# Two images instead of four in each group of scans and depthwise convolution

## The chip, the cores and the metric

The kernel runs on one core of one Trainium2 chip. The metric is the device time of one execution in microseconds (us). TensorE multiplies matrices, VectorE runs the scans and most elementwise work, ScalarE the activations, GpSimd (POOL) and SyncE (SP) issue transfers. The core has 16 DMA engines that carry all transfers.

## The reference

The input x has the shape (16, 32, 256, 256): 16 images of 32 channels. Four layers follow one another, each adding to x a function of its group normalisation `_gn(x)`:

```python
x = x + _L0_conv_ref(_gn(x), ...)   # spectral: rfft2, 32x32 modes mixed, inverse
x = x + _L1_conv_ref(_gn(x), ...)   # four directional scans, 1x1 convolution, ReLU
x = x + _L2_conv_ref(_gn(x), ...)   # depthwise 3x3 with kernels made from the image's means
x = x + _L3_conv_ref(_gn(x), ...)   # pooled gate, 1x1 convolution, 7x7 spatial attention
```

A scan of layer 1 along one axis is `out[i] = relu(w[i-1] * out[i-1] + x[i])`, with gates w that are the same for all images and channels: `w_up, w_down, w_left, w_right = sigmoid(weights)`, each of 256 by 256. The results of the four directions are concatenated, multiplied by `conv_w`, and pass a ReLU. Layer 2 pools each image to its channel means, makes a 3x3 kernel for each channel of the image with two small matrix products, and convolves; so the convolution of an image can start only when the image has left layer 1 and its statistics are complete. Layer 3 needs the statistics of layer 2's result.

## The kernel before

The program is a row of phases. Each phase allocates its own tiles and semaphores and ends with a barrier of all engines. The order in `program` is: setup; the spectral layer in three phases; `vertical_phase`, which runs the up and down scans of all images and stores their mixed sums to `pb` in memory; then the part that the change touches; then `gate_attention_phase`.

The part in question walks over the 16 images in groups of GI = 4. For each group, `scan_depthwise_phase` (L849) runs the horizontal scans of the group (left and right), adds `pb`, mixes, applies the ReLU, adds the result to x1 and stores x2. Beside it, in the same phase, it runs the depthwise convolution of the group before (`before` in `program`, `dw` in the phase) and stores y. The first group has no group before it, so its phase has no convolution. After each scan phase come two short phases: `stats_from_quarters` (the group's statistics) and `kernels_phase` (its 3x3 kernels; 18 matrix products and a few loads). After the last group, `depthwise_phase` (L1221) convolves this last group alone. A stage, below, is one scan phase; a boundary is all that lies between the last addition of one and the first scan of the next.

An image is a set of 32 channels by 256 rows; a tile has 128 partitions, for 32 channels and 4 quarters of rows (or column blocks). A step n of the phase works on image `b0 + n % GI` and chunk `n // GI` of eight rows of each quarter; there are NK = 8 chunks, so STEPS = GI * 8. The gates depend on the chunk alone and not on the image, so one load of a chunk's gates (`load_gates`, L892, eight transfers of 256 KB) serves GI steps:

```python
for n in range(STEPS):
    if n + 2 < STEPS:
        load_x(n + 2)
    if n % GI == 0 and n // GI + 1 < NK:
        load_gates(n // GI + 1)
    if dw is not None and n + 1 < STEPS:
        load_rows(n + 1)
    if n + 1 < STEPS:
        load_pb(n + 1)
```

This is SP's queue, issued in this order. The gate tile has two slots; `load_gates(k)` first waits for the scans of chunk k - 2. `load_x` (L901) has four slots. `load_rows` (L919) brings the ten rows of x2 for the convolution into `sd_tile`, which has one slot, and waits for the convolution of the step before (`conved`). `load_pb` (L907) has one slot too. GpSimd's queue issues the stores of x2 (L947) and y (L952).

VectorE's order in a step is: scan forward (L1030, and L1034 for the clamp), `add` of the step before (L1041), scan backward. One `add` is run per step. TensorE's loop body is:

```python
backward(n - 1)
taps(n, 0, EARLY, False)     # first 2 of 9 taps, wait for sd_tile
turn(n - 1)                  # transposes back; VectorE's add(n - 1) waits for it
taps(n, EARLY, TAPS, False)
forward(n, False)
```

so `turn` stands behind the first taps, and the taps (L1144) wait for `sd_tile`. ScalarE normalises (L973), applies the ReLU (L980), unloads the convolution (L998, L1001) and counts the sums for the statistics (L987, L990). `scan_depthwise_phase` unrolls STEPS on all engines but TensorE.

Of the kernel before, what the change touches and what calls it, by code (L numbers as in the profile page):

```python
# [831 lines left out]
                                       t["w_dir"], t["w_neg"], 2).then_inc(mixed, 1)  # L832


GI = 4
RC = 8
CE = RC * W
NK = QR // RC
STEPS = GI * NK
RD = 8  # L840
# [8 lines left out]
def scan_depthwise_phase(nc, top, tag, b0, x1, pb, gates, io, norm, x2, mv2, dw):  # L849
# [6 lines left out]
    with Phase(nc) as mem:  # L856
# [6 lines left out]
        w_pos, w_neg, eye = sb("w_pos", [P, 2, C]), sb("w_neg", [P, 2, C]), sb("eye", [P, C])  # L863
        bias, neg = sb("bias", [P, 1]), sb("neg", [P, GI])
        sums, total, square = sb("sums", [P, GI, 2, NK]), sb("total", [P, GI, 2]), sb("square", [P, GI])
        ps = mem.enter_context(nc.psum_tensor(tag + "ps", [P, Q, 512], F32))
        if dw is not None:
            tile, out = sb("tile", [P, RD + 2, PITCH]), sb("out", [P, 2, Q, 512])
            diag = sb("diag", [P, TAPS, C])
            sums_d, total_d, square_d = sb("sums_d", [P, GI, 2, NK]), sb("total_d", [P, GI, 2]), sb("square_d", [P, GI])  # L870
            ps_d = mem.enter_context(nc.psum_tensor(tag + "ps_d", [P, Q, 512], F32))
# [8 lines left out]
        o_out = [sem(f"o_out{i}") for i in range(2)]  # L880
        image, chunk = lambda n: b0 + n % GI, lambda n: n // GI
        flat = lambda v: v.rearrange("p q n -> p (q n)")
        rows = lambda v, at, b, k, j: bass.AP(v.tensor, at + b * (C * HW) + (k * RC + 2 * j) * W, [[HW, C], [QR * W, Q], [1, 512]])
        with nc.Block() as block:
            @block.sync
            def _(sp):
                def load_gates(k):
                    if k >= 2:
                        sp.wait_ge(step, 8 * GI * (k - 1))
                    for d in range(2):  # L890
# [971 lines left out]
```

## Time and profile before

| what | us |
|---|---|
| median of 3 runs | 9721.81 |
| lowest, highest | 9717.28, 9723.03 |
| the profiled execution's own time | 9720.09 |
| its span in the trace | 9718.4 |

In the span TensorE is busy 76%, VectorE 78%, ScalarE 41% and GpSimd 11%. These are shares over stages of different kinds; the rows below cut the span at the stages. Times in the rows are microseconds from the start of the span. A row of the timeline gives start, duration, engine, line, operation, tiles and, in brackets, the engine's idle time ahead of it and what ended that. In names of tiles `sd_` stands for the scan phases and `dw_` for the convolution alone.

### The profile page before, as it was taken

What the parts mean: (1) busy time and instruction counts of PE and PEld (TensorE: products, weight loads), DVE (VectorE), ACT (ScalarE), POOL (GpSimd) and SP (SyncE); (2) the same over time, 40 slices, a digit from 0 to 9 for tenths busy, and PEclk for the clock granted to TensorE, in tenths of its full rate; (3) what the DMA queues carried; (4) which work ended last, traced back from release to release, by engine and by line L of the source; (5) the groups of instructions that cost most, each with busy time, mean ns of one, the idle gap of its engine ahead of it and who ended that gap; (6) DMA issues with size and microseconds to landing.
All of it is one profiled execution on the core that took longest, in us unless ns stands there. A gap on an engine that the chain in (4) does not pass through costs nothing. (4 is left out here: it accounts for less than half of the span.)

```text
span 9718.4 us, 262885 instructions
## 1 busy us (share of the span) xinstructions
PE 7369.5 (76%) x114118; PEld 3890.5 (40%) x114118; DVE 7586.3 (78%) x6593; ACT 3984.0 (41%) x2886; POOL 1054.0 (11%) x1557
## 2 busy tenths in 40 slices
PE   8868885888888888544577577757779488888887
PEld 4553332333333333111344344434446245555554
DVE  7647776999999999799688688868852577777773
ACT  4410002444444444333345344535432355555553
POOL 0001110000000000010111111111110022222222
PEclk9979997999999999766789799979889799999999
DMA  9769997778788797788799899989979499999998
GB/s 324 244 184 350 349 316 173 224 207 244 221 215 233 213 238 214 177 179 172 169 244 254 185 246 253 248 190 254 248 182 242 87 165 172 167 170 169 170 173 130
DMA packets 1841601, 2087.93 MB, mean 215 GB/s; under 512 B 720966, under 2 KB 1475340, under 8 KB 1816716
## 3 DMA queue, kind: packets, MB, share of 16 engines
q1 hardware_dynamic: 1607564, 1534.59, 66.4%
q0 software_dynamic: 182016, 512.34, 20.7%
q10 hardware_dynamic: 51712, 37.76, 1.3%
q8 instruction: 87, 1.43, 0.1%
q14 instruction: 222, 1.82, 0.1%
HBM read 1390.67 MB, written 693.64 MB: 214 GB/s over the span
## 5 line engine op out<-in xcount | busy, mean ns | idle before, releaser
L1144 PE MATMUL sd_ps_d<-sd_tile,sd_diag 32*32 32x512 f32 x27648 | 1117.0, 662 | 568.6 <-DMA sd_tile<-x 555.6
L700 PE MATMUL ve_ps<-ve_S,held_w_dir 128*128 128x512 f32 x2048 | 1148.7, 644 | 493.5 <-DVE ve_S L686 489.3
L675 DVE TENSOR_TENSOR_SCAN ve_S<-ve_gate,ve_xn 128x1024 f32<-128x1024 f32 x512 | 1145.4, 2279 | 74.2 <-DMA ve_gate<-gates 46.3
L1030 DVE TENSOR_TENSOR_SCAN sd_S<-sd_gate,sd_xn 128x2048 f32<-128x2048 f32 x256 | 1131.5, 4420 | 45.5 <-PE sd_ps L1103 36.4
L681 DVE TENSOR_TENSOR_SCAN ve_M<-ve_gate,ve_S 128x1024 f32<-128x1024 f32 x512 | 1145.4, 2279 | 2.9 <-DVE ve_S L678 2.8
L1034 DVE TENSOR_TENSOR_SCAN sd_M<-sd_gate,sd_S 128x2048 f32<-128x2048 f32 x256 | 1132.7, 4425 | 8.8
L701 PE MATMUL ve_ps<-ve_M,held_w_neg 128*128 128x512 f32 x2048 | 1116.0, 628 | 0.0
L1592 PE MATMUL ga_ps<-ga_rows,ga_w_att 32*32 32x512 f32 x28672 | 1020.5, 616 | 110.1 <-DMA ga_rows<-maps 83.3
L784 ACT ACTIVATE ve_img<-ve_ps 128x1024 f32<-128x1024 f32 x256 | 492.2, 1923 | 1329.0 <-PE ve_ps L701 1329.0
L1144 PEld LDWEIGHTS sd_ps_d<-sd_tile,sd_diag 32*32 32x32 f32 x27648 | 649.5, 108 | 940.7 <-issue 780.8
L700 PEld LDWEIGHTS ve_ps<-ve_S,held_w_dir 128*128 128x128 f32 x2048 | 394.1, 202 | 1113.6 <-issue 609.5
L1592 PEld LDWEIGHTS ga_ps<-ga_rows,ga_w_att 32*32 32x32 f32 x28672 | 572.0, 104 | 476.8 <-issue 292.9
L947 POOL DMA_DIRECT2D x<-sd_x_in x512 | 275.8, 570 | 4481.8 <-DVE sd_x_in L1041 4478.5
L1526 POOL DMA_DIRECT2D y<-ga_o x512 | 448.7, 1247 | 2081.6 <-DVE ga_o L1731 2009.0
L998 ACT ACTIVATE sd_out<-sd_ps_d,shift 128x2048 f32<-128x2048 f32 x96 | 189.0, 1969 | 1117.8 <-PE sd_ps_d L1144 1117.8
L701 PEld LDWEIGHTS ve_ps<-ve_M,held_w_neg 128*128 128x128 f32 x2048 | 414.2, 202 | 537.6 <-issue 537.6
L597 PE MATMUL iv_psI<-iv_fw,iv_Z 128*128 128x512 f32 x1024 | 545.4, 683 | 101.1 <-DVE iv_xin L641 88.5
L1103 PE MATMUL sd_ps<-sd_S,sd_w_pos 32*32 32x512 f32 x8192 | 411.0, 663 | 244.3 <-DVE sd_S L1036 244.2
L795 ACT ACTIVATE ve_xn<-ve_img,ve_coef 128x1024 f32<-128x1024 f32 x256 | 555.0, 2168 | 88.4 <-DMA ve_img<-x 40.7
L1723 DVE TENSOR_REDUCE ga_cmT<-ga_psT 128x16 f32<-128x512 f32 x512 | 329.7, 686 | 328.9 <-PE ga_psT L1559 328.8
L1041 DVE TENSOR_TENSOR sd_x_in<-sd_x_in,sd_ps 128x2048 f32<-128x2048 f32 x128 | 292.4, 2285 | 301.1 <-PE sd_ps L1129 300.9
L1103 PE MATMUL sd_ps<-sd_M,sd_w_neg 32*32 32x512 f32 x8192 | 475.1, 658 | 0.9 <-issue 0.8
(188 smaller groups left out, 10075.8 us busy)
## 6 DMA issues: line engine op xcount, KB each, us to landing
ve_gate<-gates SPq DMA_DIRECT2D x518, 512.0 KB, 5.5
sp_xin<-x SPq DMA_DIRECT2D x128, 1024.0 KB
iv_xin<-x SPq DMA_DIRECT2D x128, 1024.0 KB, 15.5
x<-iv_xin POOLq DMA_DIRECT2D x128, 1024.0 KB, 8.9
ve_img<-x SPq DMA_DIRECT2D x64, 2048.0 KB
pb<-ve_img SPq DMA_DIRECT2D x64, 2048.0 KB
sd_x_in<-x SPq DMA_DIRECT2D x512, 256.0 KB, 8.4
sd_pb_in<-pb SPq DMA_DIRECT2D x512, 256.0 KB
```

The lines of the kernel that those rows point to most:

```text
L597: last = nc.tensor.matmul(psI[:, (2 * op) % 4 + h, :, :].rearrange("p o w -> p (o w)"), Z[:, u, op, h * P:(h + 1) * P], fw[:, :, :].rearra ...
L675: dve.tensor_tensor_scan(flat(S[:, d, :], r), flat(gate[d], r), flat(xn, r), 0.0, ALU.mult, ALU.add).then_inc(step, 1)
L681: last = dve.tensor_tensor_scan(flat(M[:, d, :], r), flat(gate[d], r), flat(S[:, d, :], r), 0.0, ALU.mult, ALU.min)
L700: nc.tensor.matmul(out, w_pos[:, first + d, :], S[:, d, e], start=(d == 0 and extra is None), stop=False)
L701: last = nc.tensor.matmul(out, w_neg[:, first + d, :], M[:, d, e], start=False, stop=(d == 1))
L784: act.activation(img[:, u, :, j * LN:(j + 1) * LN].rearrange("p h l -> p l h"), ps[:, j % 4, :, :].rearrange("p k (l r) -> p (k l) r", r=H ...
L795: act.activation(xn[:, k % 2, :].rearrange("p (l r) -> p l r", r=H), img[:, u, :, k * LN:(k + 1) * LN].rearrange("p h l -> p l h"), ACT.Id ...
L1030: dve.tensor_tensor_scan(order(S[:, d, :], d), order(g, d), order(xs, d), 0.0, ALU.mult, ALU.add).then_inc(step, 1)
L1034: dve.tensor_tensor_scan(order(M[:, d, :], d), order(g, d), order(S[:, d, :], d), 0.0, ALU.mult, ALU.min).then_inc(step, 1)
L1103: last = nc.tensor.matmul(ps[C * g:C * g + C, j, :], w[C * j:C * j + C, :], src[C * j:C * j + C, 512 * g:512 * g + 512], start=start, stop ...
L1144: last = nc.tensor.matmul(ps_d[C * j:C * j + C, q, :].rearrange("p (r w) -> p r w", w=W), diag[C * q:C * q + C, tap, :], tile[C * q:C * q ...
L1592: last = nc.tensor.matmul(ps[C * j:C * j + C, q, :].rearrange("p (r w) -> p r w", w=W), w_att[C * q:C * q + C, d, :], rows[C * q:C * q + C ...
```

## The change

The constant GI is 2 instead of 4. Everything that is derived from it follows: STEPS is 16 instead of 32, there are eight scan phases instead of four, each followed by the statistics and kernel phases of its group, the first phase without a convolution has two images, and the convolution alone at the end has two.

```diff
-GI = 4
+GI = 2
 RC = 8
 CE = RC * W
 NK = QR // RC
```

## Rows read from the trace of the kernel before

**Rows 1.** Stages: stretch, length, busy time per engine, clock share, DMA share, GB/s.

```profile
core 0: us, PE busy (x) PEld busy (x) DVE busy (x) ACT busy (x) POOL busy (x), PEclk, DMA share, GB/s
4013.00:4675.00 662.00, 330.76 (x6144) 100.72 (x6144) 644.10 (x288) 254.50 (x188) 66.84 (x124) 0.66 0.82 170
...
5511.00:5574.00 63.00, 11.51 (x44) 10.91 (x44) 10.99 (x46) 6.75 (x7) 2.15 (x4) 0.50 0.43 87
5574.00:6341.00 767.00, 561.87 (x15360) 343.44 (x15360) 651.61 (x301) 379.40 (x315) 135.64 (x252) 0.91 1.05 245
...
7225.00:7545.00 320.00, 307.78 (x9216) 205.15 (x9216) 89.48 (x175) 63.59 (x35) 0.00 (x0) 0.99 0.96 229
```

**Rows 2.** Waits, second to fourth scan stage: total us, times, longest.

```profile
PE sd_ps_d L1144 <- DMA sd_tile<-x: 555.6, 96, 32.7
DVE sd_x_in L1041 <- PE sd_ps L1129: 292.3, 68, 11.9
```

**Rows 3.** VectorE's timeline, third scan stage, additions of single steps.

```profile
5638.54 2.29 DVE L1041 TENSOR_TENSOR sd_x_in<-sd_x_in,sd_ps 128x2048 f32<-128x2048 f32 x1 [2.14 <-PE sd_ps L1129]
...
5683.13 2.29 DVE L1041 TENSOR_TENSOR sd_x_in<-sd_x_in,sd_ps 128x2048 f32<-128x2048 f32 x1 [3.30 <-PE sd_ps L1129]
5713.03 2.29 DVE L1041 TENSOR_TENSOR sd_x_in<-sd_x_in,sd_ps 128x2048 f32<-128x2048 f32 x1 [9.22 <-PE sd_ps L1129]
...
5778.76 2.29 DVE L1041 TENSOR_TENSOR sd_x_in<-sd_x_in,sd_ps 128x2048 f32<-128x2048 f32 x1 [2.13 <-PE sd_ps L1129]
...
6160.81 2.29 DVE L1041 TENSOR_TENSOR sd_x_in<-sd_x_in,sd_ps 128x2048 f32<-128x2048 f32 x1 [0.19 <-PE sd_ps L1129]
6191.88 2.29 DVE L1041 TENSOR_TENSOR sd_x_in<-sd_x_in,sd_ps 128x2048 f32<-128x2048 f32 x1 [10.39 <-PE sd_ps L1129]
...
6321.79 2.28 DVE L1041 TENSOR_TENSOR sd_x_in<-sd_x_in,sd_ps 128x2048 f32<-128x2048 f32 x1
```

**Rows 4.** Scans, then additions, by stage: count, duration min/median/max, first to last start.

```profile
L1030 DVE TENSOR_TENSOR_SCAN sd_S<-sd_gate,sd_xn x64: 4402/4418/4427, 4733.2 to 5493.9; 128x2048 f32<-128x2048 f32 x64
L1030 DVE TENSOR_TENSOR_SCAN sd_S<-sd_gate,sd_xn x64: 4405/4419/4426, 5574.1 to 6324.0; 128x2048 f32<-128x2048 f32 x64
L1030 DVE TENSOR_TENSOR_SCAN sd_S<-sd_gate,sd_xn x64: 4402/4418/4426, 6404.3 to 7156.7; 128x2048 f32<-128x2048 f32 x64
L1041 DVE TENSOR_TENSOR sd_x_in<-sd_x_in,sd_ps x32: 2278/2279/2287, 4040.6 to 4674.8; 128x2048 f32<-128x2048 f32 x32
L1041 DVE TENSOR_TENSOR sd_x_in<-sd_x_in,sd_ps x32: 2279/2287/2290, 4774.3 to 5510.7; 128x2048 f32<-128x2048 f32 x32
L1041 DVE TENSOR_TENSOR sd_x_in<-sd_x_in,sd_ps x32: 2278/2289/2290, 5614.7 to 6340.9; 128x2048 f32<-128x2048 f32 x32
L1041 DVE TENSOR_TENSOR sd_x_in<-sd_x_in,sd_ps x32: 2279/2289/2293, 6444.5 to 7173.4; 128x2048 f32<-128x2048 f32 x32
```

**Rows 5.** Timeline around one load of gates in the third scan stage.

```profile
5776.03 3.92 SPq L892 DMA_DIRECT2D sd_gate<-gates  x8
...
5786.18 6.94 SPq L919 DMA_DIRECT2D sd_tile<-x  x4
...
5804.14 3.89 PE L1144 MATMUL sd_ps_d<-sd_tile,sd_diag 32*32 32x512 f32 x64 [11.47 <-DMA sd_tile<-x]
...
5820.67 4.42 DVE L1030 TENSOR_TENSOR_SCAN sd_S<-sd_gate,sd_xn 128x2048 f32<-128x2048 f32 x1
```

**Rows 6.** Stretches around gate loads, columns as in the first group.

```profile
5556.00:5567.00 11.00, 0.00 (x0) 0.00 (x0) 0.00 (x0) 0.00 (x0) 0.00 (x0) 0.50 1.07 217
...
4368.00:4372.00 4.00, 1.41 (x32) 0.49 (x33) 3.97 (x4) 1.52 (x1) 1.26 (x3) 0.50 0.36 70
```

**Rows 7.** SP's timeline, first scan stage, one load of gates.

```profile
4339.91 3.91 SPq L892 DMA_DIRECT2D sd_gate<-gates  x8
```

**Rows 8.** The convolution alone: end of each image's statistics, first to last start.

```profile
L1296 DVE BATCH_NORM_AGGREGATE dw_agg<-dw_bns x4: 1022/1022/1023, 7310.8 to 7544.0; 128x2 f32<-128x192 f32 x4
```

## The prediction

> **What bounds the kernel now.** I read the stage table first, then the waits of the stretch, then VectorE's accumulations one by one, and last the queue of transfers around one gate load.
>
> The stage table [rows 1] shows three regimes. The scan stage without a convolution takes 662 us with the 16 DMA engines busy 0.82 of it. The mixed stages, which run the scans beside the convolution of the group before, have a DMA share of 1.05 (the third scan stage is shown), and VectorE busy only 652 of 767 us. Between two such stages lie some 63 us in which no engine does much. The tail, the convolution of the last four images alone, has TensorE busy 308 of 320 us.
>
> The waits of the mixed stages say what ends last there [rows 2]: TensorE waits 555.6 us, 96 times (once per step), for the rows of `sd_tile`, and VectorE waits 292.3 us for TensorE's `turn`, which stands behind the first two taps on that tile. So a late tile delays the taps, then `turn`, then `add`, then the next scan.
>
> VectorE's `add` (L1041) runs once per step, so its starts are the clock of the stage. In the stage without a convolution they lie (4674.8 - 4040.6)/31 = 20.46 us apart [rows 4]: that is VectorE's own work, the floor. In the mixed stage, the reader sees two lengths [rows 3]. From 5683.13 to 5713.03 it is 29.9 us, then the next three steps take (5778.76 - 5713.03)/3 = 21.9 each; at the end, where no gates are loaded any more, six take (6321.79 - 6191.88)/6 = 21.65 each. The long one comes once per four steps, the step in which SP issues the eight gate transfers of the next chunk. What happens in it [rows 5]: SP issues the gates at 5776.03, the tile's rows at 5786.18 behind them, and TensorE has sat idle 11.47 us for the tile when it starts at 5804.14. I read this as a stage at the limit of its transfers: every gate chunk is paid for.
>
> **The change, part by part.** GI = 2 makes eight scan stages of 16 steps out of four of 32. The scans, mixing, loads and stores per image stay the same. What changes is (a) which steps run beside a convolution, (b) how many gate chunks are loaded, (c) how many stage boundaries there are, (d) the length of the tail.
>
> (a, b) The first stage keeps 16 of its 32 steps. Sixteen steps go at 20.46: -327.3 us. Here gates come every two steps instead of four. In the kernel before, the first gates of such a burst are issued at 4339.91 [rows 7] and the DMA share has fallen to 0.36 by the stretch from 4368 to 4372 [rows 6], so the queue is empty within 33 us; two steps last 40.9, so I cost this at nothing. The cover is the idle DMA time; were it gone, six chunks at the mixed stages' price (8.93, below) would cost 54 us.
>
> The mixed stages go from three of 32 steps to seven of 16. All the gates (8 chunks) are loaded once per stage, so the stages with a convolution load 56 chunks instead of 24. Price of a chunk, from the third scan stage [rows 3]: five cycles of four steps, from the add at 5683.13 to the one at 6160.81, take 95.54 each; four steps without gates take 4 x 21.65 = 86.6; the chunk is 8.93 us. With a chunk in every second step a pair of steps takes 2 x 21.65 + 8.93 = 52.23. Bounds of the pair: below, the shortest long step shown with a step at VectorE's floor, 29.9 + 20.46 = 50.4; above, the pair's bytes (two steps of four 1.05 MB blocks and 1.31 MB of rows, and 2.10 MB of gates: 13.1 MB) at the rate of a stretch that is mostly a gate burst, 217 GB/s [rows 6], 60.4. I take 52.23: 13.1 MB in that time are 251 GB/s, which is near the 245 that the mixed stage moves in the mean [rows 1].
>
> A limit from the Trainium skill is to be weighed against this. The burst of gates moves 217 GB/s at a share of 1.07 [rows 6]. The page "DMA: Bandwidth & Descriptors", section "Where 436 GB/s comes from", puts the binding limit of a transfer between HBM and SBUF at about 358 GB/s; by that a chunk of 2.10 MB would be 5.9 us, an estimate, the pair 49.2 and the whole change +260 us instead of +388. The trace does not agree, so the sum goes by the rows.
>
> One new stage, from its first scan: to the first add 5614.7 - 5574.1 = 40.6 us; the next interval, which already holds the load of chunk 1, 23.8; six pairs for chunks 2 to 7, 313.4; one step without gates, 21.65; the last, 6340.9 - 6321.8 = 19.1 [rows 3, 4]. Sum 418.6, times seven 2930. Before, from first scan to last add: 777.5 + 766.8 + 769.1 = 2313.5 [rows 4]. Difference +616.9.
>
> Is a gate chunk in time? It is now read two steps after its issue instead of four. In the trace SP issues it at 5776.03; the rows issued behind it on the same queue have landed by 5804.14; two steps on, the scan that would read it starts at 5820.67 [rows 5]. That leaves 16.5 us, and the issue waits for nothing new: in both kernels it follows the last scan of the chunk before. Behind it on SP stand the rows and the `pb` block of the next step, and TensorE waits for both; that wait is the price above.
>
> (c) A boundary, from the last add to the next first scan, is 5574.1 - 5510.7 = 63.4 and 6404.3 - 6340.9 = 63.4 us, and 58.5 after the stage without a convolution (4733.2 - 4674.8) [rows 4]. It holds the last counts, the drain of the stores, the statistics, the kernel MLP and the first loads, each the same number of instructions whatever the group. Four more between mixed stages: +253.6. The bounds are 58.5 and 63.4 each.
>
> (d) In the tail an image ends every (7544.0 - 7310.8)/3 = 77.7 us [rows 8]. Two fewer: -155.5.
>
> Sum: 616.9 - 327.3 + 253.6 - 155.5 = +387.7 us on the profiled execution's 9720.09 (its span is 9718.4), so 10107.8. That execution lies 1.7 us under the median of 9721.81, so I say 10110. Written by the pair length p, the change is 42p - 1806: each microsecond of p is 42 us.
>
> **Rivals.** *Gates partly hidden.* If the stage is not limited by transfers, the extra chunks slip into gaps and a step stays at the mean of the four-step cycle, p = 95.54/2 = 47.8: +200, 9920. For it: VectorE's floor leaves over a microsecond per gate-free step (21.65 against 20.46). Against: the share of 1.05 and a long step at every chunk shown. The Trainium skill, "Perfetto Trace Analysis", section "Identifying the Most-Contended Engine", warns that busy shares of 16 DMA engines mislead and wants bytes against the HBM peak, which by the 245 GB/s here is two thirds: headroom, and so this rival. The chunk's 8.93 us in the trace speaks against it.
>
> *Faster.* More of the convolution runs beside the scans and less alone. If every mixed step ran at VectorE's floor, p = 40.9 and the change is -88 us, 9632. It decides at p = 43.0, 21.5 us per step with its gates. Only gate-free steps come near that. The same page's section "Optimization Strategy" says that interleaving regimes with different bounds may gain; the two regimes here both keep the DMA engines busy (0.82 and 0.96 [rows 1]), so the trace gives it little.
>
> *Worse.* Two bursts closer together do not let the queue recover, or the chunk comes late and VectorE waits at its first scan. At the burst's rate p is 60.4, +731, 10451; 5 us late in each of 42 chunks is +210, 10318.
>
> **How the numbers follow.** The forecast (p from 50 to 55, no gate cost in the first stage or a little) gets 0.76; partly hidden 0.08; faster 0.03; worse 0.13. p of 50.4 gives 10031; p of 54.5 gives 10203, and 54 us in the first stage would come on top. The range is 10020 to 10240; it leaves about one in ten on either side. Faster by over 0.2% (about what a measurement of this kernel can tell from no change) 0.03, within it 0.01, slower 0.96.
>
> **What would show it.** Right: the first stage still has adds 20.5 us apart; the mixed stages alternate between some 31 and some 21 us; seven of them take about 419 us from first scan to last add; boundaries of 63 us; a tail of some 165 us; the wait of TensorE for `sd_tile` grows by some 214 us (42 chunks in the pairs, against 18 in the cycles before, at 8.93). Wrong: mixed steps that do not alternate, a VectorE scan that waits for gates, boundaries that shrink with the group, or adds in the first stage further apart than 20.5.

## The result, and the profile after

The changed kernel takes 10148.4 us (median of four runs, 10141.15 to 10153.2) against 9722.42 for the kernel before; the ratio is 1.0437, with a 95% interval of 1.0419 to 1.0455. It is slower by 426 us, inside the forecast range (10020 to 10240) and 38 us above the forecast of 10110.

The stage table of the changed kernel answers to [rows 1]: the first stage, a boundary, two mixed stages, and the tail with two images.

```profile
4008.00:4342.00 334.00, 180.50 (x3072) 53.66 (x3072) 321.00 (x143) 124.25 (x92) 32.30 (x60) 0.58 0.90 186
...
4827.00:4887.00 60.00, 11.50 (x44) 10.94 (x44) 11.00 (x47) 6.75 (x7) 2.15 (x4) 0.50 0.47 93
4887.00:5312.00 425.00, 286.48 (x7680) 172.66 (x7680) 324.72 (x149) 186.65 (x155) 66.81 (x124) 0.87 1.02 234
...
5371.00:5797.00 426.00, 289.86 (x7680) 174.16 (x7680) 324.61 (x148) 186.88 (x156) 66.69 (x124) 0.86 1.02 234
...
7789.00:7954.00 165.00, 156.22 (x4608) 102.92 (x4608) 43.59 (x85) 31.69 (x17) 0.00 (x0) 0.98 0.89 213
```

A mixed stage of 16 steps takes 426 us where half of one of 32 took 383. VectorE works 325 us in it, half of the 652 before: it has the same work and stands longer.

The waits of the seven mixed stages, as in [rows 2] for three:

```profile
PE sd_ps_d L1144 <- DMA sd_tile<-x: 938.3, 112, 32.8
DVE sd_x_in L1041 <- PE sd_ps L1129: 565.1, 89, 12.4
```

The wait of TensorE for the rows of the convolution grew by 382.7 us, from 5.8 to 8.4 us per step. The first wait of each stage, before its first step, is 31.5 to 32.8 us long, and there are four more of these: 129 us. The other 254 us lie in the steps.

The additions on VectorE's timeline in one mixed stage, as in [rows 3]:

```profile
5411.78 2.29 DVE L1041 TENSOR_TENSOR sd_x_in<-sd_x_in,sd_ps 128x2048 f32<-128x2048 f32 x1 [1.47 <-PE sd_ps L1129]
5436.30 2.29 DVE L1041 TENSOR_TENSOR sd_x_in<-sd_x_in,sd_ps 128x2048 f32<-128x2048 f32 x1 [2.21 <-PE sd_ps L1129]
5467.34 2.29 DVE L1041 TENSOR_TENSOR sd_x_in<-sd_x_in,sd_ps 128x2048 f32<-128x2048 f32 x1 [10.36 <-PE sd_ps L1129]
5487.97 2.28 DVE L1041 TENSOR_TENSOR sd_x_in<-sd_x_in,sd_ps 128x2048 f32<-128x2048 f32 x1
5520.98 2.29 DVE L1041 TENSOR_TENSOR sd_x_in<-sd_x_in,sd_ps 128x2048 f32<-128x2048 f32 x1 [12.34 <-PE sd_ps L1129]
5542.43 2.29 DVE L1041 TENSOR_TENSOR sd_x_in<-sd_x_in,sd_ps 128x2048 f32<-128x2048 f32 x1 [0.74 <-PE sd_ps L1129]
```

The reader sees the alternation: 31.0, 20.6, 33.0, 21.5 us. In the long ones VectorE stands 10.4 and 12.3 us for `turn`; in the short ones hardly at all. The queue around one of the long steps, as in [rows 5]:

```profile
5435.23 3.92 SPq L892 DMA_DIRECT2D sd_gate<-gates  x8
5443.72 7.92 SPq L919 DMA_DIRECT2D sd_tile<-x  x4
...
5462.64 3.50 PE L1144 MATMUL sd_ps_d<-sd_tile,sd_diag 32*32 32x512 f32 x64 [12.42 <-DMA sd_tile<-x]
...
5469.55 4.42 DVE L1030 TENSOR_TENSOR_SCAN sd_S<-sd_gate,sd_xn 128x2048 f32<-128x2048 f32 x1
```

Gates, then rows, then the convolution 18.9 us after SP began to issue the rows. The gates themselves are never late: no scan of the mixed stages waits for them.

Scans and additions by stage, for the first stage and one mixed stage, as in [rows 4], and the tail's images as in [rows 8]:

```profile
L1030 DVE TENSOR_TENSOR_SCAN sd_S<-sd_gate,sd_xn x32: 4415/4420/4425, 4008.2 to 4324.6; 128x2048 f32<-128x2048 f32 x32
L1041 DVE TENSOR_TENSOR sd_x_in<-sd_x_in,sd_ps x16: 2279/2279/2286, 4035.6 to 4342.4; 128x2048 f32<-128x2048 f32 x16
L1030 DVE TENSOR_TENSOR_SCAN sd_S<-sd_gate,sd_xn x32: 4402/4419/4426, 5371.2 to 5780.3; 128x2048 f32<-128x2048 f32 x32
L1041 DVE TENSOR_TENSOR sd_x_in<-sd_x_in,sd_ps x16: 2276/2287/2290, 5411.8 to 5797.2; 128x2048 f32<-128x2048 f32 x16
```

```profile
L1296 DVE BATCH_NORM_AGGREGATE dw_agg<-dw_bns x2: 1021/1022/1022, 7875.9 to 7953.6; 128x2 f32<-128x192 f32 x2
```

The first stage keeps its 20.45 us per step ((4342.4 - 4035.6)/15), with gates in every second step. This mixed stage takes 5797.2 - 5371.2 = 426.0 from first scan to last add.

### The profile page after: what moved, and what is told of

Read it like the earlier page. It is cut to its first block and busy times, and to the rows that moved or that the text cites. A ratio compares the mean times of both kernels' runs of the same rounds, so it can differ in the third digit from the quotient of the medians.

```text
span 10142.0 us, 263462 instructions
## 1 busy us (share of the span) xinstructions
PE 7436.4 (73%) x114294; PEld 3963.8 (39%) x114294; DVE 7580.0 (75%) x6679; ACT 4016.7 (40%) x2940; POOL 1087.5 (11%) x1621
## 5 line engine op out<-in xcount | busy, mean ns | idle before, releaser
L1144 PE MATMUL sd_ps_d<-sd_tile,sd_diag 32*32 32x512 f32 x32256 | 1331.3, 673 | 984.3 <-DMA sd_tile<-x 938.3
L1144 PEld LDWEIGHTS sd_ps_d<-sd_tile,sd_diag 32*32 32x32 f32 x32256 | 753.7, 109 | 1451.4 <-issue 1266.2
L998 ACT ACTIVATE sd_out<-sd_ps_d,shift 128x2048 f32<-128x2048 f32 x112 | 220.5, 1968 | 1547.0 <-PE sd_ps_d L1144 1547.0
L795 ACT ACTIVATE ve_xn<-ve_img,ve_coef 128x1024 f32<-128x1024 f32 x256 | 554.8, 2168 | 85.4 <-DMA ve_img<-x 40.6
```

The source lines that it names most:

```text
L795: act.activation(xn[:, k % 2, :].rearrange("p (l r) -> p l r", r=H), img[:, u, :, k * LN:(k + 1) * LN].rearrange("p h l -> p l h"), ACT.Id ...
L1144: last = nc.tensor.matmul(ps_d[C * j:C * j + C, q, :].rearrange("p (r w) -> p r w", w=W), diag[C * q:C * q + C, tap, :], tile[C * q:C * q ...
```

## The experiments

The theory is that of the prediction: the mixed stages are at the limit of their transfers, so each chunk of gates (2.1 MB) costs what its transfer takes. A pair is a long and a short step; with groups of two the mean pair of the seven mixed stages is 53.1 us. The edits are shown against the changed kernel where the groups are of two, unless they hold GI themselves, and against the kernel before where they are of four; `...` marks lines that are left out.

**Without the gates of chunks 2 to 7** (the scans reuse the two chunks that are there, so the output is another).

```diff
-GI = 4
+GI = 2
-                    if n % GI == 0 and n // GI + 1 < NK:
+                    if n == 0:
                         load_gates(n // GI + 1)
-                        dve.wait_ge(gate_full[k % 2], 128 * (k // 2 + 1))
+                        dve.wait_ge(gate_full[k % 2], 128)
```

> Groups of two, but only the gates of chunks 0 and 1 are loaded in each stage; the scans of chunks 2 to 7 reuse them, so the output is not the reference's. Theory (a chunk of gates costs what its transfer takes): the long steps vanish, a pair of steps in the mixed stages falls from 53.1 to about 43.3 us, and 42 pairs give back some 410 us, so about 9735. Rival (the short stages themselves slow the steps, by starting and draining more often): pairs stay above 50 and the time above 10000.

Measured: 9755.1 us, ratio to the kernel before 1.0021 (1.0007 to 1.0034). The pair is 43.8 us in the mean. One mixed stage, the shortest of the seven:

```profile
L1041 DVE TENSOR_TENSOR sd_x_in<-sd_x_in,sd_ps x16: 2279/2286/2289, 5299.2 to 5622.2; 128x2048 f32<-128x2048 f32 x16
```

Fifteen intervals in 323.0 us, 21.5 each, where those of the changed kernel's stage above take 385.4; in the mean of the seven stages it is 328.0 against 383.6. So 393 of the 426 us are these gates, 9.4 us for each of 42 chunks. In this stage the DMA engines still have a share of 1.03 and move 239 GB/s (1.02 and 234 in the changed kernel): it is shorter by the bytes of the gates, at no lower rate. What is left of the change (more stages, a shorter tail, more convolution beside the scans) comes to 20 or 30 us.

**Gates behind the rows in SP's queue.**

```diff
-                    if n % GI == 0 and n // GI + 1 < NK:
-                        load_gates(n // GI + 1)
                     if dw is not None and n + 1 < STEPS:
                         load_rows(n + 1)
                     if n + 1 < STEPS:
                         load_pb(n + 1)
+                    if n % GI == 0 and n // GI + 1 < NK:
+                        load_gates(n // GI + 1)
```

> Groups of two, all gates loaded, but SP issues a step's gates behind the rows and the pb block of the next step instead of ahead of them. Theory (the stage is at the limit of its transfers, a chunk costs its bytes wherever it stands in the queue): pairs stay between 51 and 54 us, time 10100 to 10160. Rival (the order in the queue is the cost, because the rows, in a tile with one slot, stand behind 2.1 MB of gates): pairs fall to 44 to 47 us, 250 to 380 us less, 9770 to 9900.

Measured: 10163.2 us, 1.0440 (1.0422 to 1.0457); the mean pair is 53.2. This order gains nothing. SP's timeline and TensorE's taps show why:

```profile
5460.36 1.87 SPq L919 DMA_DIRECT2D sd_tile<-x  x4
5463.54 5.50 SPq L907 DMA_DIRECT2D sd_pb_in<-pb  x4
5469.09 5.48 SPq L892 DMA_DIRECT2D sd_gate<-gates  x8
5469.98 4.08 PE L1144 MATMUL sd_ps_d<-sd_tile,sd_diag 32*32 32x512 f32 x64 [3.12 <-DMA sd_tile<-x]
5474.67 2.49 SPq L901 DMA_DIRECT2D sd_x_in<-x  x4
...
5483.48 7.98 SPq L919 DMA_DIRECT2D sd_tile<-x  x4
```

The rows ahead of the gates are in time (3.12 us of waiting); the next rows, issued 14 us after the gates, now stand behind them, and their issue alone takes 7.98 us instead of 1.87. The long step has moved by one. And the gates now come late, which they never do in the changed kernel:

```profile
DVE sd_S L1030 <- DMA sd_gate<-gates: 68.7, 36, 4.3
```

So this run shows that the other order is no better; what the order alone is worth, with gates that come in time, it does not show.

**Groups of four with the gates loaded twice,** the second time into a tile that nothing reads.

```diff
+        spare = sb("spare", [P, 2, Q, 512])
...
                     if n % GI == 0 and n // GI + 1 < NK:
                         load_gates(n // GI + 1)
+                    if n % GI == 2 and n // GI + 1 < NK:
+                        load_spare(n // GI + 1)
```

> Groups of four, with an eight-transfer load of the same gates into a spare tile in the middle of every four steps; nothing reads it. So the number of gate chunks in a step's queue is that of groups of two, without the boundaries. Theory: 7 more chunks in each of three mixed stages at about 9 us, +190, near 9910, and the added chunk makes its own step long. Rival (the added time of groups of two lies in the short stages and not in the chunks): under +50.

Measured: 9932.1 us, 1.0202 (1.0181 to 1.0222): 203 us for 21 chunks in the mixed stages, 9.7 each (10.2 by the stages of the two traces, 2528.2 us against 2313.5). One stage:

```profile
L1054 DVE TENSOR_TENSOR sd_x_in<-sd_x_in,sd_ps x32: 2278/2289/2290, 5677.9 to 6478.5; 128x2048 f32<-128x2048 f32 x32
```

31 intervals take 800.6 us where they took 726.2 in the third stage before [rows 4]. No boundary was added, so the cost is the chunk's, wherever it comes from.

**Groups of eight,** the price list run the other way. The edit is `GI = 8`.

> Groups of eight. The same prices worked the other way: first stage 32 more steps without a convolution at 20.46 us, +655; one mixed stage of 64 steps (40.6 + 23.8 + 61 x 21.65 + 6 x 8.93 + 19.1 = 1458) for three of 32 (2313.5), -856; two boundaries fewer, -127; four more images in the tail, +311. Sum -17: about 9705. Rival (fewer gates and boundaries win as much as the change lost): half of the 426 us back, 9510 or less.

Measured: 9729.7 us, 0.9998 (0.9989 to 1.0008): no change, 25 us above the estimate. The gains and losses cancel as worked out, so between four and eight nothing is won or lost, and the steep part lies at two.

**Half of the gates:** of chunks 2 to 7 only the first direction's are loaded (the other direction reuses old ones, so the output is another).

```diff
-                    for d in range(2):
+                    for d in range(2 if k < 2 else 1):
...
-                        dve.wait_ge(gate_full[k % 2], 128 * (k // 2 + 1))
+                        dve.wait_ge(gate_full[k % 2], 128 + 64 * (k // 2))
```

> Groups of two; of chunks 2 to 7 only the gates of the first direction are loaded (half the bytes and half the issues), the second direction reuses those of chunks 0 and 1, so the output is not the reference's. Theory (the cost follows the bytes): half of the 393 us that all these gates cost, near 9950. Rival (a cost per burst, whatever its size): over 10050, or, if half a burst fits into the idle time, under 9850.

Measured: 9959.9 us, 1.0242 (1.0222 to 1.0263); 188 us less than the changed kernel, against 393 without any gates, and a mean pair of 48.9, between 43.8 and 53.1. The cost goes with the bytes, or with the issues, which were halved too.

**Gates spread:** four transfers in each of the two steps, and each direction's gates have their own semaphore.

```diff
-                    if n % GI == 0 and n // GI + 1 < NK:
-                        load_gates(n // GI + 1)
+                    if n // GI + 1 < NK:
+                        part = 2 * Q // GI
+                        load_gates(n // GI + 1, n % GI * part, n % GI * part + part)
...
```

> Groups of two; the eight gate transfers of a chunk are issued four in each of the two steps, left direction first. Same bytes, no burst. Theory (transfer-limited): the alternation of 31 and 21 us goes, but two steps together stay at 51 to 54, time 10100 to 10165. Rival (the burst is the cost: what it delays is lost, and the idle time after it is not used): two steps together fall to 45 to 48, time 9800 to 9950.

Measured: 10101.3 us, 1.0388 (1.0367 to 1.0408). Long and short steps are gone (25.6 and 26.0 in the mean), and two steps take 51.5 us, 1.6 less than a pair. Under full traffic the burst itself is a small part of the cost. The same with groups of four (two transfers in every step):

> Groups of four, two gate transfers in every step instead of eight in every fourth. Theory: the same bytes; with groups of two the spreading was worth 47 us for 42 chunks, so for 18 chunks about 20 us, near 9705. Rival (without a burst the chunk fits into idle time): 150 us less, 9570.

Measured: 9718.5 us, 0.9990 (0.9981 to 0.9999), some 12 us.

**Without the pb blocks** (those of the first step are reused, so the output is another). pb is issued behind the rows of its step, so the rows of that step do not wait for it; the transfers of the next step stand behind it. The edit also takes SP's wait in `load_pb` out of the queue.

```diff
-                    if n + 1 < STEPS:
-                        load_pb(n + 1)
...
-                    wait_alone(pe, pb_full, 64 * n + 64, passed)
+                    wait_alone(pe, pb_full, 64, passed)
```

> Groups of two, all gates loaded, but the pb block only for the first step of each stage; later steps reuse it, so the output is not the reference's. The pb block is 1.05 MB per step and not what TensorE waits for. Theory (transfer-limited): two steps are relieved of 2.1 MB, as much as one chunk of gates, some 8.5 us off a pair of 53, pairs near 44.5, 9800 or less. Rival (the wait for the rows is the latency of a tile with one slot, the transfers have room): pairs stay at 50 to 53, time above 10050.

Measured: 9936.3 us, 1.0217 (1.0198 to 1.0236). The pair falls to 48.8, by 4.3 us: half of what the theory gave for the same bytes. One mixed stage and the timeline of one long step in it:

```profile
5318.00:5715.00 397.00, 288.56 (x7680) 176.73 (x7680) 324.28 (x148) 186.82 (x155) 66.69 (x124) 0.88 0.87 212
```

```profile
5427.71 3.92 SPq L892 DMA_DIRECT2D sd_gate<-gates  x8
...
5437.10 3.51 SPq L919 DMA_DIRECT2D sd_tile<-x  x4
...
5453.24 4.08 PE L1142 MATMUL sd_ps_d<-sd_tile,sd_diag 32*32 32x512 f32 x64 [9.26 <-DMA sd_tile<-x]
```

The DMA share is 0.87 over the stage, so there is room, and yet the step with the gates is long: 27.7 us in the mean, with 9.26 us of waiting for the rows here. The stretch from the gates' issue to the taps, and the one from there to the next taps, show where the room is:

```profile
5427.70:5453.20 25.50, 14.87 (x447) 9.34 (x416) 22.70 (x11) 13.28 (x11) 4.28 (x8) 0.91 1.07 269
5453.20:5475.90 22.70, 18.89 (x480) 11.49 (x481) 16.36 (x8) 9.18 (x9) 4.30 (x8) 0.88 0.70 162
```

Ahead of the rows the engines are full (1.07); the room (0.70) lies behind them. In the changed kernel both stretches are full: 1.10 from 5435.2 to 5462.6 and 1.01 from 5462.6 to 5484.0. So the theory is too simple. What counts, as I read it, is the transfer time ahead of the rows, between the end of one convolution, when their slot is free, and their landing. In the changed kernel both hold at once: the rows stand behind the gates, and the engines have no room to make up for it. No run shows this alone: by the kernel's access patterns a block of pb goes in pieces of 512 B and a chunk of gates in pieces of 2 KB, so equal bytes need not be equal transfers.

**Two slots for the rows,** so that they are issued a step earlier, with groups of two and of four. TensorE's loop body then holds two steps, because each has its own slot.

```diff
-            tile, out = sb("tile", [P, RD + 2, PITCH]), sb("out", [P, 2, Q, 512])
+            tile, out = sb("tile", [P, 2, RD + 2, PITCH]), sb("out", [P, 2, Q, 512])
...
-                with pe.Fori(1, STEPS) as n:
+                body(1, 1, 0)
+                with pe.Fori(1, STEPS // 2) as pair:
+                    for u in range(2):
+                        body(pair * 2 + u, u, pair)
```

> Groups of two; the tile of the convolution's rows has two slots, so SP issues the rows of a step one step earlier. Theory (transfer-limited): a pair stays above 50, time 10050 to 10150. Rival (the exposed latency of a tile with one slot sets the step, the transfers have room): pairs fall to 42 to 45, time 9680 to 9830.

> Groups of four, as before, with the two slots for the rows. Theory: the four-step cycle of 96 us moves 24.1 MB and stays above 92, time 9650 to 9730. Rival (latency): steps come near VectorE's 20.5 us, some 3 us off each of 93, 9430 to 9550.

Measured: 10431.5 us (1.0727, 1.0706 to 1.0749) with groups of two and 10147.2 us (1.0429, 1.0412 to 1.0447) with four: 283 us slower than the changed kernel and 418 us slower than the kernel before, where both theories had a gain or nothing. The third stage with groups of four, TensorE's waits in it, and the code loads of the page:

```profile
5736.00:6651.00 915.00, 655.89 (x15360) 337.89 (x15360) 651.97 (x303) 380.94 (x315) 135.50 (x252) 0.86 0.87 208
```

```profile
PE sd_ps_d L1146 <- issue: 104.1, 42, 5.0
PE sd_ps L1105 <- issue: 91.7, 38, 6.0
...
PE sd_ps_d L1146 <- DMA sd_tile<-x: 33.1, 1, 33.1
```

```profile
q8 instruction: 512, 8.39, 0.4%
```

The wait for the rows is gone but for the first of the stage; in its place TensorE stands up to 6 us at a time for nothing but its own issue, and the instruction queue carries 8.39 MB instead of 1.43; in the third stage alone it is 2.41 MB against 0.10. Only TensorE's loop has changed its code so much, so I read this as the doubled loop being fetched anew as it runs. So these two runs do not decide between the theories, and what two slots would bring without it stays open.

**Two of ten rows copied instead of loaded.** ScalarE copies the last two rows of the tile to the first two (0.63 us), and SP loads eight.

```diff
-                        r0 = 1 if (q, k) == (0, 0) else 0
+                        r0 = 2 if k else 1 if q == 0 else 0
...
                     act.wait_ge(conved, n + 1)
+                    if (n + 1) % ND:
+                        act.activation(tile[:, 0:2, COL:COL + W], tile[:, RD:RD + 2, COL:COL + W], ACT.Copy).then_inc(carried, 1)
...
```

> Groups of four; two of the ten rows of each tile are copied by ScalarE from the end of the tile before instead of loaded, in seven of eight steps, so the mean step moves 0.23 MB less. Theory: 0.93 us less per step where transfers set it, some 60 to 85 us in 93 steps, 9640 to 9670. Rival (latency): the copy lengthens the way to the rows by a microsecond, no gain or up to 90 us lost, 9720 to 9810.

> Groups of four, both edits. Theory: the gains add, some 80 to 105 us, 9620 to 9650. Rival: no more than the better of the two alone.

Measured, with groups of four: 9622.7 us, 0.9895 (0.9880 to 0.9910), and with the spread gates 9597.8 us, 0.9868 (0.9853 to 0.9883). Both beat both kernels. The third stage of each, and TensorE's wait for the rows in the three mixed stages (555.6 us before, [rows 2]):

```profile
5536.00:6275.00 739.00, 575.98 (x15360) 335.49 (x15360) 650.85 (x301) 395.59 (x343) 135.54 (x252) 0.89 1.01 244
```

```profile
PE sd_ps_d L1149 <- DMA sd_tile<-x: 366.9, 75, 33.0
```

```profile
5532.00:6263.00 731.00, 581.54 (x15360) 347.41 (x15360) 651.57 (x300) 394.47 (x343) 135.54 (x252) 0.89 1.03 247
```

```profile
PE sd_ps_d L1153 <- DMA sd_tile<-x: 386.8, 93, 33.3
```

With the copy alone 108 us are 1.16 us for each of 93 steps, more than the 0.93 expected, and both kernels came out faster than their forecast ranges. The bytes taken off are those on the way to the taps, which fits the reading above; that this is why they gave more was not shown.

## Why the prediction was right, and where it missed

| term | forecast, us | measured in the trace, us |
|---|---|---|
| mixed stages, seven for three | +616.9 | 2977.2 - 2313.5 = +663.7 |
| first stage, 16 steps fewer | -327.3 | 15 x 20.45 - 31 x 20.46 = -327.5 |
| boundaries | +253.6 | 469.5 - 237.3 = +232.2 |
| tail, two images fewer | -155.5 | -154.0 |
| rest of the program | 0 | +9.2 |
| span | +387.7 | 10142.0 - 9718.4 = +423.6 |

The measured boundaries include the way from the last addition to the convolution alone (52.1 and 49.7 us). That the sum missed by only 36 us is in part luck: the mixed stages cost 47 us more than forecast, and the boundaries 21 us less.

*What bounds the mixed stages.* Most signs held: a long step at every chunk, the alternation, no late gates. The wait for `sd_tile` grew by 382.7 us where 214 were forecast: 129 of these are the first waits of four more stages, which that figure had left out, and the 254 us in the steps are still 40 more. "At the limit of its transfers" was half of the mechanism. The run without pb has transfers to spare over a stage and long steps still; the gates are paid for where the rows stand behind them. In the changed kernel both readings give the same price, so the forecast did not depend on which was right, and that much of it is luck.

*The price of a chunk* is the term that was mis-sized. I had 8.93 us from the cycles of four steps. The runs give 9.3 (53.1 less 43.8, by pairs), 9.4, and 9.7 to 10.2. The pair was 53.1 instead of 52.23, which is 37 of the 47 us by which the mixed stages exceed the forecast; the first interval of each stage, 25.5 instead of 23.8, and the way to the first add, 41.7 instead of 40.6, add 19, and the last two intervals give 8 back. My estimate of 5.9 us, by the limit of the Trainium skill ("DMA: Bandwidth & Descriptors", "Where 436 GB/s comes from"), is clearly too low here: the chunk costs 9.3 to 10.2.

*Boundaries.* Between mixed stages they are 59.5 to 60.1 us, not 63.4, and 61.0 after the first stage, not 58.5. In the run with groups of four and gates loaded twice they are 63.4 and 63.6 again, with groups of two always 59.2 to 60.4. I had named boundaries that shrink with the group as a sign of being wrong, and here it came: "the same number of instructions whatever the group" did not give the same time. The traces of the two kernels show where the difference lies: between mixed stages, from VectorE's last statistic of the scan phase (L1089) to TensorE's first product of the next phase (L229) it is 9.2 us with four and 5.8 to 6.2 with two, while the other parts agree to half a microsecond and the last store lands 8.9 us after the last addition in both. After the first stage it is the other way, 4.5 with four and 7.8 with two. That stretch holds the end of the phase, its semaphores cleared and the barrier; why its length changes stays open.

*The first stage and the tail* came out to within 1.5 us. Twice the gates cost nothing where the DMA engines had been idle (share 0.90 instead of 0.82).

*The rest.* The attention stage took 2162.9 us in this execution and 2148.7 in that of before (from its first coefficient, L1629, to the end of the span). In the other runs, which all leave it alone, it took 2143.3 to 2162.4, with groups of two 2149.2 to 2162.4, so these 14 us can't be put down to the change.

*The rivals.* Partly hidden gates (p = 47.8) fell: the pair is 53.1, and headroom shows only when pb is left out. The faster case would have needed p under 43.0; even without gates p is 43.8. The worse case fell too: p stayed far from 60.4.

## What to carry to other kernels

When work shares a load with its neighbours (here one chunk of gates for all images of a group), a smaller group multiplies the load; price it in the stage where it will run, where the same 2.1 MB cost nothing beside DMA engines with idle time and over nine microseconds beside full ones. Find the transfer whose landing ends the step and count what stands ahead of it: taking bytes off that path paid here (1.2 us per step), putting the gates behind the rows did not, and spreading them over the steps won 47 of the 426 us.

## What the runs showed of the hardware

TensorE's loop over one step (15360 matmul and 15360 weight-load records in 32 steps, so 480 of each) left the instruction queue at 1.43 MB for the whole program; with two steps in the body it was 8.39 MB, with stalls of up to 6 us, and the kernel took 418 us longer. The Trainium skill, "Runtime: NRT & Kernel Launch", section "Instruction fetch mechanics", says that a taken branch whose target lies outside the current window of pages has to wait for a fetch. The doubled loop's rows agree; of the size of that window they show only that the loop of 960 records was not fetched anew and the one of 1920 was.
